# A weight ring on eight cores: a kept tile's slot is taken later, two gate units are loaded sooner, and the last unit comes in halves

## The diff under test

`ctx_k` moves from the tenth place to behind `ffn2_1`, so its slot is now one that an `os_bc` unit has left; the ScalarE copy of its first quarter moves behind the second `ffn1` unit's magnitudes. The two gate units move ahead of `ffn1_2` and `ffn1_3`. The last unit of all, `ex7_d1`, is loaded as two transfers of half a unit, and TensorE starts on the first half when that has landed.

```diff
-LOADS = (["la_ctx", "la_k", "la_q", "la_v", "la_o", "os_v0", "os_v1", "ca_ctx", "ca_k", "ctx_k"] + [f"os_bc{n}" for n in range(16)] + [f"ffn1_{n}" for n in range(4)]
-         + ["os_g0", "os_g1", "ffn2_0", "ffn2_1", "ffn2_2", "os_o0", "os_o1", "ffn2_3", "ca_v", "ctx_v"]
+LOADS = (["la_ctx", "la_k", "la_q", "la_v", "la_o", "os_v0", "os_v1", "ca_ctx", "ca_k"] + [f"os_bc{n}" for n in range(16)] + ["ffn1_0", "ffn1_1", "os_g0", "os_g1", "ffn1_2", "ffn1_3"]
+         + ["ffn2_0", "ffn2_1", "ctx_k", "ffn2_2", "os_o0", "os_o1", "ffn2_3", "ca_v", "ctx_v"]
...
+HALVED = ("la_ctx", "ex7_d1")
...
-        if name == "la_ctx":
-            sp.dma_start(slot[:, 0:UNIT // 2], source[:, 0:UNIT // 2]).then_inc(self.m.ctx_half, 16)
+        if name in HALVED:
+            sp.dma_start(slot[:, 0:UNIT // 2], source[:, 0:UNIT // 2]).then_inc(self.m.first_half, 16)
             slot, source = slot[:, UNIT // 2:], source[:, UNIT // 2:]
         sp.dma_start(slot, source).then_inc(self.loaded[self.slot[name]], 16)
...
         norm.scalar_columns(act, 1)
-        m.context_copy(act, 0)
         act.wait_ge(projected, 1)
...
         m.magnitudes(act, 0, 1)
+        m.context_copy(act, 0)
         act.wait_ge(run_ready, 5)
...
-                ring.wait(pe, name)
+                if name in HALVED:
+                    pe.wait_ge(m.first_half, 32)
+                else:
+                    ring.wait(pe, name)
                 for n in range(2 * part, 2 * part + 2):
+                    if name in HALVED and n == NF - 1:
+                        ring.wait(pe, name)
```

More of the change, by code:

```diff
@@ L294, in tensor @@
         pe.wait_ge(m.consts, 16)
-        pe.wait_ge(m.ctx_half, 16)
+        pe.wait_ge(m.first_half, 16)
         ring.wait(pe, "la_ctx")
@@ L463, in vector @@
             if t == 0:
-                dve.wait_ge(m.ctx_half, 16)
+                dve.wait_ge(m.first_half, 16)
             if t == KC // 2:
@@ L1773, in __init__ @@
         self.ps = whole.enter_context(nc.psum_tensor("ps", [P, 8, 512], F32))
-        (self.consts, self.x_loaded, self.x_ready, self.ctx_half, self.quantized, self.params_loaded, self.ffn_done, self.stored,
+        (self.consts, self.x_loaded, self.x_ready, self.first_half, self.quantized, self.params_loaded, self.ffn_done, self.stored,
          self.rope_loaded, self.ctx_turned, self.ffn_hidden, self.constants_loaded) = (
-            self.sem(n) for n in ("consts", "x_loaded", "x_ready", "ctx_half", "quantized", "params_loaded", "ffn_done", "stored",
+            self.sem(n) for n in ("consts", "x_loaded", "x_ready", "first_half", "quantized", "params_loaded", "ffn_done", "stored",
                                    "rope_loaded", "ctx_turned", "ffn_hidden", "constants_loaded"))
```

## What the kernel has to compute

```python
x = x + _L0_xattn_ref(ctx_1024, _layernorm(x), ...)   # "la": latents attend to context and themselves
x = x + _L0_attn_ref(_layernorm(x), ...)              # "os": gated oscillator scan, W_in, W_bc, W_out
x = x + _L0_ffn_ref(_layernorm(x), ...)               # "ffn": ternary weights w1, w2, scale from mean |w|
x = x + _L1_xattn_ref(_layernorm(x), ctx_1024, ...)   # "ca": cross attention, 16 heads
x = x + _L1_attn_ref(_layernorm(x), ...)              # "li": causal linear attention
x = x + _L1_ffn_ref(_layernorm(x), ...)               # "ex": 8 experts of width 1024, best 2 per row
# in "os":   gate = x @ W_in[:DI].T;  bc = value @ W_bc.T, each vector divided by its length
#            out = ((scan(bc, value) + skip * value) * silu(gate)) @ W_out.T
# in "ffn":  weight_quant(w) needs mean(|w|) of the whole matrix before any weight is rounded
# in "ca":   k = xkv @ Wk.T depends on the context alone, not on x
```

## Baseline

| what | value |
|---|---|
| median of three runs | 308.25 us |
| the profiled execution's own time | 307.43 us |
| its span, slowest core (all cores: 301.7 to 305.6) | 305.6 us |
| busy: TensorE / VectorE / ScalarE | 275.8 / 168.2 / 132.4 us |
| read from HBM | 96.85 MB |
| units in the queue (ring and work area) | 81 + 9 |
| from issue to landing, units issued at 120 to 160 us | 15.0 / 21.4 / 27.8 us (least, median, most) |
| the same, issued at 160 to 200 us | 17.3 / 21.5 / 29.6 us |

### Its profile

The page is one execution under the profiler, slowest core; times in us unless marked ns, Lnnn a source line. Parts: engine busy times, 40 slices in busy tenths (PEclk is TensorE's granted clock), DMA queues, the critical chain, the costliest instruction groups (busy, mean ns, idle before and its releaser), DMA issues.

```text
span 305.6 us, 4441 instructions; the slowest of 8 cores (301.7 to 305.6 us)
## 1 busy us (share of the span) xinstructions
PE 275.8 (90%) x1762; PEld 121.7 (40%) x1762; DVE 168.2 (55%) x398; ACT 132.4 (43%) x254; POOL 0.6 (0%) x6
## 2 busy tenths in 40 slices
PE   8799999999999978989788788999999999996764
PEld 3543444753333336554334545533333333331222
DVE  0875447388999969789746743554532332331221
ACT  1411234389757868999978542341011011010110
POOL 0000000000000000000000000000000000000000
PEclk9999999997999999999999999999999999999999
DMA  7999999987399999999999999999999999999991
GB/s 209 327 328 343 351 339 337 339 308 278 116 278 323 343 335 343 344 345 313 372 330 351 317 323 327 354 335 347 352 334 351 338 344 335 329 323 358 334 350 33
DMA packets 14139, 97.27 MB, mean 318 GB/s; under 512 B 1595, under 2 KB 1979, under 8 KB 2598
## 3 DMA queue, kind: packets, MB, share of 16 engines
q1 hardware_dynamic: 14118, 96.98, 94.0%
HBM read 96.85 MB, written 0.13 MB: 317 GB/s over the span
## 4 chain that ended last, share of the span: by engine, by line
PE 57%; DMA 19%; ACT 12%; DVE 8%; issue 3%; SPq 0%; DVEq 0%
DMA ring<-in_weights 17%; PE ps L1576 14%; PE ps L1601 6%; PE ps L337 5%; PE ps L317 5%; PE ps L701 5%; PE ps L213 4%; PE ps L1931 2%; PE ps L245 2%; DMA ring<-in_la_ctx 2%; ACT work L1339 2%; ACT ring L1904 2%; ACT ring L1893 1%; ACT L182 1%; PE ps L725 1%
## 5 line engine op out<-in xcount | busy, mean ns | idle before, releaser
L1576 PE MATMUL ps<-ring,work 128*64 128x512 f32 x216 | 49.2, 595 | 2.4 <-DMA ring<-in_weights 1.9
L1655 ACT COPY work<-ps 128x512 f32<-128x512 f32 x8 | 4.7, 587 | 75.4 <-PE ps L1585 75.4
L1931 PE MATMUL ps<-ring 128*128 128x512 f32 x64 | 31.5, 631 | 0.0
L701 PE MATMUL ps<-ring,work 128*64 128x512 f32 x128 | 28.2, 595 | 0.0
L1576 PEld LDWEIGHTS ps<-ring,work 128*64 128x64 f32 x216 | 14.7, 136 | 29.6 <-issue 24.2
L1601 PE MATMUL ps<-ring,work 128*64 128x512 f32 x88 | 20.2, 595 | 2.7 <-DMA ring<-in_weights 2.7
L213 PE MATMUL ps<-ring,work 128*64 128x256 f32 (+1 forms) x128 | 13.8, 357 | 5.0 <-DMA ring<-in_weights 1.5
L1712 DVE TENSOR_SCALAR work<-ps 128x512 f32<-128x512 f32 x8 | 5.5, 690 | 22.9 <-PE ps L1576 22.9
L1931 PEld LDWEIGHTS ps<-ring 128*128 128x128 f32 x64 | 11.7, 195 | 13.7 <-issue 13.6
L701 PEld LDWEIGHTS ps<-ring,work 128*64 128x64 f32 x128 | 8.9, 138 | 18.5 <-issue 18.5
L1710 DVE TENSOR_SCALAR work<-ps 128x512 f32<-128x512 f32 x7 | 4.8, 692 | 20.6 <-PE ps L1576 20.5
(11 more groups left out here) (375 smaller groups left out, 420.2 us busy)
## 6 DMA issues: line engine op xcount, KB each, us to landing
ring<-in_weights SPq DMA_DIRECT2D x81, 1024.0 KB, 23.1
work<-in_weights SPq DMA_DIRECT2D x9, 1024.0 KB, 21.5
ring<-in_la_ctx SPq DMA_DIRECT2D x2, 512.0 KB, 6.7
work<-in_rope SPq DMA_DIRECT2D x1, 512.0 KB, 10.4
vectors<-in_vectors SPq DMA_DIRECT2D x1, 219.5 KB, 7.5
work<-in_table SPq DMA_DIRECT2D x1, 192.0 KB
work<-in_expert_b SPq DMA_DIRECT2D x1, 192.0 KB
x_rows<-in_x SPq DMA_DIRECT2D x1, 128.0 KB, 7.8
```

The lines of the kernel that those rows point to most:

```text
L701: last = pe.matmul(ps[64 * half:64 * half + 64, BC[j % 2], :], value[:, KC * kh + c, :], ring.unit(name)[:, c, :], start=kh == 0 and c == ...
L1576: last = pe.matmul(out[64 * half:64 * half + 64, :], (xt if centred else xn)[:, c, :], ring.unit(name)[:, 2 * (c % 2) + half, :], start=ce ...
L1931: last = pe.matmul(out, lhs, rhs, start=c == 0, stop=c == KC - 1)
```

## Expected

The prediction took the load queue to bound the kernel: its last dry spell plus the bytes left at 343 GB/s. From 308.25 us it took 3.05 us for the slot and 0.4 us for the halves: 304.8 us, range 303.2 to 307.2 us.

## Measured

Faster: a run takes 1.2% less time than it did.

The changed kernel took 305.35 us (median of nine runs, 304.84 to 307.60). Nine runs of the kernel before, the first three and six more, had a median of 309.93 us. The ratio is 0.9881, with a 95% interval of 0.9851 to 0.9910: 1.2% faster, about 3.7 us. The profiled execution took 305.7 us. Its cores' spans are 301.5 to 303.8 us, all at a granted clock of 0.986 or more (1.00 is the level of 2.4 GHz).

A forecast was written before the change was run, and what follows sets the result against it.

The forecast's parts named there:

- the slot's term: Around 68 to 84 us: late context keys put one more unit, 1.048 MB at 343 GB/s, in the queue; 3.05 us off.
- the term of the halves: At the end: the first half's matmuls fill the 0.41 us gap between the last two units' matmuls; 0.4 us off.
- the end is the last dry spell plus the bytes left: Whole kernel: the queue runs dry once, around 68 to 84 us; the bytes left then come at 343 GB/s.
- The gate order: In the middle: moves no bytes, takes away TensorE's wait for the gate units, adds nothing of its own.
- the advance of the compute: In the middle: compute moves ahead by 2 to 3 us, so slots keep coming early enough for the earlier queue.
- that the last landing still ends the kernel: At the end: the kernel ends when its bytes have come, so the extra unit takes 3.05 us off the end.
- The way it could have gone wrong: Oscillator: ScalarE waits for ffn1_2 and ffn1_3, the queue runs dry later or moves bytes more slowly; only 0.4 us, 307.9 us.

## Review

### Why the prediction was right about the time, and where its terms were off

**The cause.** The kernel got 1.2% faster (ratio 0.9881, interval 0.9851 to 0.9910) because the context keys, a tile that is made on the chip and not loaded, now take their ring slot late: one more weight unit is in the load queue before the queue runs dry at 68 to 88 us. The idle DMA time from 64 to 96 us fell from 5.3 to 2.0 us a core. With the late slot alone it was 2.5 us; with the whole change in a ring of 16 slots in place of 17, which takes that one unit away again, it was back at 5.1 us. The spans of single cores at full clock followed: the slot alone took 2.8 us off on each of two chips (307.1 to 304.3 us, 304.0 to 301.2 us), and the change with 16 slots only 0.4 us (307.1 to 306.7 us). The forecast was 304.8 us from 308.25 us, a ratio of 0.989; measured were 305.35 us and 0.988.

The number came out closer than its terms (304.8 against 305.35 us), and that is in part luck: the slot's term was too large, the term of the halves is not resolved, and the forecast started from a median of 308.25 us of three runs where nine gave 309.93 us.

**That the end is the last dry spell plus the bytes left.** This held in the main: between 96 and 290 us the queue was busy at a share of 0.99 or more on every core in both kernels, so no later hole took the gain back, and the slot that is given back behind `ffn2_1` left none. But the rate from there on is not fixed. In the one profiled execution of each kernel, the cores moved 65.5 MB from 96 to 290 us in the changed kernel and 65.7 MB before. Of the 0.74 MB won in the hole 0.46 MB was left at 290 us (1.77 MB moved after that, against 2.23 MB), and the mean core span was 1.2 us shorter (303.8 to 302.6 us).

**The size of the slot's part, 3.05 us.** This term was too large when it is read in bytes. It took a unit of 1.048 MB at 343 GB/s. From 64 to 96 us the eight cores moved 8.88 MB each on average before and 9.62 MB after (GB/s times length, summed over the stretches), 0.74 MB more, which at 340 GB/s is 2.2 us; the slot alone moved 9.64 MB, the change with 16 slots 8.87 MB. The idle time fell by 3.3 us, but the bytes rose by less. The likely reason is that other cores had used part of what an idle one left: while core 5 stood at 215 GB/s between 80 and 84 us in the kernel before, core 4 ran at 393.

```profile
80.00:84.00 4.00, 4.00 (x20) 1.29 (x18) 3.86 (x9) 2.36 (x4) 0.00 (x0) 1.00 0.96 393
```

With the hole filled on all cores there is less of that: the busy part of 64 to 96 us ran at 333 GB/s before (8.88 MB in 26.7 us) and 321 GB/s after (9.62 MB in 30.0 us). The Trainium skill says in "HBM Reference", section "Specifications (TRN2)", that the two cores of a domain share 716 GB/s and that a core streaming alone goes well above its share; the 393 GB/s beside a half idle core and the 340 GB/s of the steady stretch agree with that. That cores 4 and 5 are such a pair is not shown by a run here. The core spans give 2.8 us for the slot, between 2.2 and 3.05 us, and their scatter of over a microsecond allows either.

**The gate order.** The prediction said that it moves no bytes and adds nothing of its own; nothing that was measured speaks against it, but the reason was not quite the one given. It took the advance of the compute from the gate order; the slot alone already removes the gate wait (on core 0 the gate matmuls started at 105.08 us with no wait, against 105.47 us and a second wait up to 108.48 us before). The order alone only turned the wait for the gates' transfer into one of 2.6 to 4.4 us for VectorE. The advance was also smaller than the 2 to 3 us that were forecast: the context keys' matmuls that follow the gates (L1931 before, L1937 after) began 0.8 us sooner on the average of eight cores, 1.4 to 3.1 us on the four cores that had waited longest for the gates and up to 1.1 us later on the others. With the gates moved alone, the single cores' mean was 307.4 us (18 cores) against 308.5 us (12), a difference that is within its scatter of 1.3 us; a small part for the order is not excluded by it.

**The halves, 0.4 us.** The gap between the matmuls of the last two units was 0.38 to 0.77 us on seven cores before, and too short on the eighth to part their rows, and that bounds what halves can give while the last unit ends the kernel. No timing here resolves it. In the changed kernel it mattered on one core of eight, where 1.11 us of matmuls followed the last half in place of 1.97 us behind the last unit.

**The step that failed: that the last landing still ends the kernel.** It was assumed that 3.05 us at the last transfer are 3.05 us at the end. In the changed kernel the end hangs on the last unit on only one of eight cores. On four of them TensorE, from the landing of the second last expert's last unit on, works 6.9 us with short hand-overs (293.24 to 300.14 us on the slowest core: 1.94 + 0.60 + 0.59 + 3.70 us) and finds both last units there. What this cost is small, by an estimate from the trace: where TensorE did wait for the last landing, its matmuls began 0.5 to 1.2 us behind the last bytes that moved, and on the seven cores that no longer wait for it they began on the last half 0.6 to 1.4 us behind them. So the chain held back between nothing and 0.9 us. It starts at a transfer's landing itself, so an earlier queue still moves it.

**The way it could have gone wrong** was that ScalarE, now waiting for the last `ffn1` units in the oscillator, would keep slots from coming free sooner, and the queue would run dry later or move its bytes more slowly. No later hole appeared. TensorE did wait for VectorE and ScalarE there (0.7 to 1.0 us each, on the cores of the changed kernel), and the rate from 96 to 290 us was 0.4% lower in the profiled execution; neither took the gain away.

### What to carry to other kernels

When a load queue of fixed depth bounds a kernel, look for the stretch where it runs dry, and count what holds a slot there without being loaded: a tile that is kept, and not needed yet, can cost up to one transfer's time at the very end, some seventy transfers later. Such a gain is at most the bytes that fit in the hole; here it was 0.74 MB of a unit's 1.048 MB. Check what stands right behind the last landing before counting all of it: work that only followed the transfers can become the end. And check the granted clock in every execution, as the next section shows.

### What the runs showed of the hardware that was not expected

On the two later chips the granted clock fell to 0.81 for long stretches on some cores, in pairs (0 and 1, 6 and 7 in the execution shown here), and stayed at 1.00 on others in the same execution. Windows of core 0 of the changed kernel in such an execution (columns: us, busy time of each engine, granted clock, DMA share, GB/s):

```profile
120.00:130.00 10.00, 9.80 (x60) 5.83 (x61) 7.56 (x19) 9.95 (x12) 0.00 (x0) 1.00 1.00 347
130.00:140.00 10.00, 8.67 (x86) 5.01 (x85) 9.04 (x17) 9.76 (x17) 0.00 (x0) 1.00 0.99 310
140.00:150.00 10.00, 8.94 (x29) 3.61 (x29) 8.82 (x20) 9.97 (x8) 0.21 (x1) 0.88 1.01 365
150.00:160.00 10.00, 8.50 (x47) 3.64 (x43) 3.91 (x15) 6.77 (x12) 0.00 (x0) 0.81 0.99 336
```

TensorE had been 8.7 to 9.8 us busy of every 10 before it fell. Core 4 was about as busy from 120 to 140 us of the same execution (9.61 and 8.98 us) and stayed at 1.00. At 0.81, which lies between the two levels of 1.2 and 2.4 GHz, 16 matmuls of 128x512 took 4.43 us on core 0, against 3.65 us on core 4 at 1.00:

```profile
207.30 4.43 PE L1577 MATMUL ps<-ring,work 128*64 128x512 f32 x16 [0.46 <-ACT work L1651]
```

```profile
207.89 3.65 PE L1577 MATMUL ps<-ring,work 128*64 128x512 f32 x16
```

At that clock the experts are bound by TensorE and not by the queue: on core 0 TensorE was busy 20.00 us of every 20 from 220 to 300 us, while the queue had run out before the end (a DMA share of 0.64 from 280 to 300 us and 0.04 after). Core 0 ended at 318.1 us, core 4 at 300.4 us, in one execution. Then no earlier transfer helps. The Trainium skill, "TensorE: Matmul & The Clock Gate", section "Seeing it yourself", tells of a peak-current limiter with a clock of 13/16, which is 0.81; the number agrees, but it puts the whole die at that clock, and here cores 0 and 1 had it while cores 2 and 3 of the same die did not.

On one chip, where the kernel before and three kernels with the late slot ran in turn, the clock fell on far more cores of the three kernels with the late slot than of the kernel before (a mean clock under 0.975 in 15 of 88 core executions before, and in 40, 46 and 40 of 48 with the slot). All cores stayed above 0.97 in five of eleven executions before and in none of eighteen with the slot. In an earlier set of runs on the same chip it was low on 44 of 56 core executions before and 28 of 32 with the slot alone, and in the nine runs that gave the result it was never below 0.983. Whether the change makes the fall likelier, by leaving TensorE less idle between 100 and 110 us, or whether the chip's state did it, stays open: no run separates them. The question is not a small one, since where the clock fell in that set the whole times were 4% above those of the undisturbed kernel before. Where it falls, the gain of this change is not there.

Second, the rate between 84 and 88 us was 240 to 285 GB/s a core at a DMA share of 0.92 to 1.02, in the kernel before and the changed one alike, against 340 later. What slows the transfers there was not tried.
